# Reordering one tile's stages on three engines: the attention output's normalisation behind the first row maximum, the second half of gate and up between the two groups of transposes

## What was changed

Only the order of steps, and three waits, are changed; no operation is added, removed or resized. The mask product in `scores` has full height in both kernels.

- DVE: in even sections `shift` moves from behind top(0) to behind `result`, so that `out_natural` stands directly behind the first row maximum; `residual` follows `shift`. In odd sections `shift` stays, and `norm_stats` moves from ahead of out_t to behind `result`.
- PE: `gate_up(1)` moves between shifted_t(0) and shifted_t(1). `out_natural` moves forward: ahead of scores(t,1) in even sections, ahead of inputs_t in odd ones. `project_v` (even) moves behind scores(t+1,0). values(1) comes before values(0), and each half has its own waits.
- POOL: `quantise` moves ahead of add_bias (even) and first_norm (odd). In the diff quantise_hidden and split_qk stand behind them as before; the even section has first_norm written last, but `norm` is never true there.
- ACT: before it copies the attention output it waits for both halves of `values`.

```diff
--- before.py
+++ after.py
@@ -479,10 +479,9 @@
                     last.then_inc(p_tr[half], 1)
 
                 def values(c, half):
-                    if half == 0:
-                        pe.wait_ge(v_ok, c.even + 2)
-                        if c.projects:
-                            pe.wait_ge(q_cp if c.s == 0 else k_cp, c.pair(0))
+                    pe.wait_ge(v_ok, c.even + 2)
+                    if c.projects:
+                        pe.wait_ge(q_cp if c.s == 0 else k_cp, c.pair(0))
                     pe.wait_ge(p_ok[half], c.tile(0))
                     for n in range(HPC * half, HPC * (half + 1)):
                         g, j = n // 4, n % 4
@@ -594,38 +593,72 @@
                     last.then_inc(xq_tr, 1)
 
                 def body(c):
-                    if c.ffn:
-                        quant_t(c)
-                    if c.attn:
-                        scores(c.t, 1)
-                    if c.projects:
-                        inputs_t(c)
-                    if c.outp:
-                        out_natural(c)
-                    if c.down:
-                        hidden_t(c)
-                    if c.outp:
-                        out_t(c)
-                    if c.down:
-                        down(c)
-                    if c.ffn:
-                        gate_up(c, 0)
-                    if c.outp:
-                        out_proj(c)
-                    if c.projects:
-                        project_qk(c)
-                    if c.attn:
-                        shifted_t(c, 0)
-                        shifted_t(c, 1)
-                    if c.ffn:
-                        gate_up(c, 1)
-                    if c.projects and c.s == 0:
-                        project_v(c)
-                    if c.ahead:
-                        scores(c.t + 1, 0)
-                    if c.attn:
-                        values(c, 0)
-                        values(c, 1)
+                    if c.s == 0:
+                        if c.ffn:
+                            quant_t(c)
+                        if c.outp:
+                            out_natural(c)
+                        if c.attn:
+                            scores(c.t, 1)
+                        if c.projects:
+                            inputs_t(c)
+                        if c.down:
+                            hidden_t(c)
+                        if c.outp:
+                            out_t(c)
+                        if c.down:
+                            down(c)
+                        if c.ffn:
+                            gate_up(c, 0)
+                        if c.outp:
+                            out_proj(c)
+                        if c.projects:
+                            project_qk(c)
+                        if c.attn:
+                            shifted_t(c, 0)
+                        if c.ffn:
+                            gate_up(c, 1)
+                        if c.attn:
+                            shifted_t(c, 1)
+                        if c.ahead:
+                            scores(c.t + 1, 0)
+                        if c.projects:
+                            project_v(c)
+                        if c.attn:
+                            values(c, 1)
+                            values(c, 0)
+                    else:
+                        if c.ffn:
+                            quant_t(c)
+                        if c.attn:
+                            scores(c.t, 1)
+                        if c.outp:
+                            out_natural(c)
+                        if c.projects:
+                            inputs_t(c)
+                        if c.down:
+                            hidden_t(c)
+                        if c.outp:
+                            out_t(c)
+                        if c.down:
+                            down(c)
+                        if c.ffn:
+                            gate_up(c, 0)
+                        if c.outp:
+                            out_proj(c)
+                        if c.projects:
+                            project_qk(c)
+                        if c.attn:
+                            shifted_t(c, 0)
+                        if c.ffn:
+                            gate_up(c, 1)
+                        if c.attn:
+                            shifted_t(c, 1)
+                        if c.ahead:
+                            scores(c.t + 1, 0)
+                        if c.attn:
+                            values(c, 1)
+                            values(c, 0)
 
                 walk(pe, body)
 
@@ -676,6 +709,7 @@
                     nc.scalar.activation(h_t[:, :], T16, ACT.Copy, bias=-ROUND16).then_inc(ht_ok, 1)
 
                 def values(c):
+                    act.wait_ge(pv_mm[0], c.tile(0))
                     act.wait_ge(pv_mm[1], c.tile(0))
                     wait(act, on_tr, c.tile(1))
                     nc.scalar.copy(o_raw[:, :], B6).then_inc(o_ok, 1)
@@ -832,30 +866,57 @@
                     nc.vector.tensor_scalar(ln1[:, :, 1], mv1[:, :, 1], LN_EPS, None, ALU.add).then_inc(ln1_sm, 2)
 
                 def body(c):
-                    if c.attn:
-                        top(c, 0)
-                        shift(c)
-                    if c.outp:
-                        out_natural(c)
-                    if c.attn:
-                        top(c, 1)
-                    if c.norm:
-                        norm_stats(c)
-                    if c.outp:
-                        out_t(c)
-                    if c.down:
-                        result(c)
-                    if c.outp:
-                        residual(c)
-                    if c.ffn:
-                        gated(c, 0)
-                    if c.norm:
-                        first_norm(c)
-                    if c.outp:
-                        row_scales(c)
-                    if c.ffn:
-                        gated(c, 1)
-                        hidden_scales(c)
+                    if c.s == 0:
+                        if c.attn:
+                            top(c, 0)
+                        if c.outp:
+                            out_natural(c)
+                        if c.attn:
+                            top(c, 1)
+                        if c.outp:
+                            out_t(c)
+                        if c.down:
+                            result(c)
+                        if c.attn:
+                            shift(c)
+                        if c.outp:
+                            residual(c)
+                        if c.norm:
+                            norm_stats(c)
+                        if c.ffn:
+                            gated(c, 0)
+                        if c.norm:
+                            first_norm(c)
+                        if c.outp:
+                            row_scales(c)
+                        if c.ffn:
+                            gated(c, 1)
+                            hidden_scales(c)
+                    else:
+                        if c.attn:
+                            top(c, 0)
+                            shift(c)
+                        if c.outp:
+                            out_natural(c)
+                        if c.attn:
+                            top(c, 1)
+                        if c.outp:
+                            out_t(c)
+                        if c.down:
+                            result(c)
+                        if c.norm:
+                            norm_stats(c)
+                        if c.outp:
+                            residual(c)
+                        if c.ffn:
+                            gated(c, 0)
+                        if c.norm:
+                            first_norm(c)
+                        if c.outp:
+                            row_scales(c)
+                        if c.ffn:
+                            gated(c, 1)
+                            hidden_scales(c)
 
                 walk(dve, body)
 
@@ -937,20 +998,32 @@
                     split(whole[:, :], [dst[:, n].rearrange("p c s q -> p (c s q)") for n in (HI, LO)], hi_ok, lo_ok, c)
 
                 def body(c):
-                    if c.projects:
-                        split_inputs(c)
-                    if c.outp:
-                        centre(c)
-                    if c.norm:
-                        first_norm(c)
-                    if c.projects and c.s == 0:
-                        add_bias(c)
-                    if c.outp:
-                        quantise(c)
-                    if c.ffn:
-                        quantise_hidden(c)
-                    if c.projects:
-                        split_qk(c)
+                    if c.s == 0:
+                        if c.projects:
+                            split_inputs(c)
+                        if c.outp:
+                            centre(c)
+                            quantise(c)
+                        if c.projects:
+                            add_bias(c)
+                        if c.ffn:
```

(17 more changed lines are left out.)

## What the kernel has to compute

```python
x = x + tanh(g_xattn) * attention(layernorm(x), ctx, ctx)      # 16 heads of 16, causal softmax
x = x + tanh(g_ffn) * ffn(layernorm(x))
# ffn: bit(x, w) = act_quant(x) @ weight_quant(w).T
#   act_quant: round(x * 127 / rowmax|x|), clipped, scaled back; weight_quant: ternary weights
#   ffn(x) = bit(silu(bit(x, w_gate)) * bit(x, w_up), w_down)  # inner size 1024
```

## The kernel as it stood

| | |
|---|---|
| median of 3 runs | 1961.45 us (1960.06 to 1961.69) |
| the profiled execution | 1965.01 us, of which the traced span is 1963.3 us |
| granted TensorE clock, mean over the span | 0.979 of full speed |
| busy share of the span | PE 84%, PEld 67%, DVE 79%, ACT 61%, POOL 57% |
| DMA | 158.25 MB in 116594 packets, 49.4% of the 16 engines' time on the one hardware queue |

### Profiler output for the unedited kernel

The page is one execution under the profiler, slowest core; times in us unless marked ns, Lnnn a source line. Parts: engine busy times, 40 slices in busy tenths (PEclk is TensorE's granted clock), DMA queues, the critical chain, the costliest instruction groups (busy, mean ns, idle before and its releaser), DMA issues.

```text
span 1963.3 us, 45018 instructions
## 1 busy us (share of the span) xinstructions
PE 1642.3 (84%) x15430; PEld 1313.5 (67%) x15430; DVE 1557.3 (79%) x3481; ACT 1201.6 (61%) x2505; POOL 1126.7 (57%) x1743
## 2 busy tenths in 40 slices
PE   3788888888888888888888888888888888888884
PEld 2666666767767667766676676766776666667662
DVE  4388888888888888888888888888888888888874
ACT  2366666666666666666666666666666666666652
POOL 3456656655665665665665666556566566566531
PEclk8799999999999999999999999999999999999986
DMA  3654554545545555455455454554545545555420
GB/s 105 99 82 74 86 86 78 87 80 83 88 74 90 82 80 91 74 86 85 78 86 81 83 89 74 88 83 79 89 77 84 87 75 88 82 82 90 68 41 11
DMA packets 116594, 158.25 MB, mean 81 GB/s; under 512 B 14608, under 2 KB 66960, under 8 KB 116368
## 3 DMA queue, kind: packets, MB, share of 16 engines
q1 hardware_dynamic: 115088, 155.24, 49.4%
q10 hardware_dynamic: 1280, 0.14, 0.0%
HBM read 37.88 MB, written 16.78 MB: 28 GB/s over the span
## 4 chain that ended last, share of the span: by engine, by line
PE 39%; DVE 39%; issue 13%; ACT 5%; POOL 2%; DVEq 0%; DMA 0%; POOLq 0%; SPq 0%; ACTq 0%
PE psum L478 11%; DVE row_max L729 11%; PE psum L542 9%; PE psum L570 8%; DVE sm L798 8%; PE psum L512 5%; DVE gu L752 4%; DVE h L756 4%; ACT th L654 4%; PE psum L586 3%; DVE st L823 2%; DVE row_rcp L742 2%; DVE o_n L745 1%; DVE sm L803 1%; PE psum L502 1%
## 5 line engine op out<-in xcount | busy, mean ns | idle before, releaser
L905 POOL TENSOR_SCALAR hq<-h,sm 128x1024 f16<-128x1024 f32 x128 | 143.2, 1119 | 337.7 <-DVE sm L808 337.7
L729 DVE TENSOR_REDUCE row_max<-psum 128x8 f32<-128x1024 f32 x256 | 311.0, 1215 | 18.7 <-PE psum L470 18.2
L639 ACT ACTIVATE s_low<-psum,row_max 128x128 f32<-128x128 f32 x1024 | 278.0, 383 | 33.5 <-DVE row_max L729 33.5
L646 ACT ACTIVATE prob_t<-psum 128x1024 f32<-128x1024 f32 x256 | 261.5, 1022 | 8.9 <-PE psum L478 4.8
L752 DVE SCALAR_TENSOR_TENSOR gu<-th,psum 128x512 f32<-128x512 f32 x256 | 174.7, 682 | 111.4 <-ACT th L654 111.4
L470 PE MATMUL psum<-k_stk,q_stk 96*128 96x256 f32 x1024 | 204.6, 322 | 56.0 <-DMA q_stk<-q_t 55.9
L654 ACT ACTIVATE th<-psum,sm 128x512 f32<-128x512 f32 x256 | 182.5, 713 | 109.4 <-PE psum L570 109.4
L478 PE MATMUL psum<-ident,s_low 128*128 128x128 f32 x2048 | 245.4, 273 | 0.0
L885 POOL TENSOR_SCALAR xc<-x,ln 128x256 f32<-128x256 f32 x128 | 61.3, 479 | 306.5 <-DVE ln L777 306.5
L470 PEld LDWEIGHTS psum<-k_stk,q_stk 96*128 96x128 f32 x1024 | 154.0, 190 | 113.6 <-issue 86.0
L478 PEld LDWEIGHTS psum<-ident,s_low 128*128 128x128 f32 x2048 | 227.9, 142 | 0.0
(11 more groups left out here) (111 smaller groups left out, 3767.6 us busy)
## 6 DMA issues: line engine op xcount, KB each, us to landing
k_stk<-k_t SPq DMA_DIRECT2D x384, 128.0 KB, 4.3
q_stk<-q_t SPq DMA_DIRECT2D x192, 256.0 KB, 5.7
c_in<-in_ctx SPq DMA_DIRECT2D x64, 256.0 KB
x_in<-in_x SPq DMA_DIRECT2D x64, 256.0 KB
out<-y SPq DMA_DIRECT2D x128, 128.0 KB
g_nat<-in_L_ffn_w_gate SPq DMA_DIRECT2D x1, 1024.0 KB, 8.7
g_nat<-in_L_ffn_w_up SPq DMA_DIRECT2D x1, 1024.0 KB, 11.1
g_nat<-in_L_ffn_w_down SPq DMA_DIRECT2D x1, 1024.0 KB, 13.0
```

Of the source, the lines that this page charges most:

```text
L639: last = nc.scalar.activation(s_low[:, HPC + n, :], S_B[1][:, n * P:(n + 1) * P], ACT.Identity, bias=row_max[:, HPC + n:HPC + n + 1])
L646: nc.scalar.activation(prob_t[:, HPC * half:HPC * (half + 1), :].rearrange("p h k -> p (h k)"), S_B[half], ACT.Exp).then_inc(p_ok[half], 1)
L729: nc.vector.tensor_reduce(out=row_max[:, HPC * half:HPC * (half + 1)], in_=S_B[half].rearrange("p (h k) -> p h k", k=P), axis=AX.X, op=ALU ...
```

## Forecast, written ahead of the run

The bound was taken as a chain of waits alternating between PE and DVE. The pair falls from 28.99 to 28.72 us; taken as 0.25 saved, times 63, 16 us, giving 1945.5 us, range 1920 to 1977.

## Measured

Run time went down by 1.3%.

| | before | after |
|---|---|---|
| median | 1961.57 us (4 runs) | 1936.56 us (1935.46 to 1937.48, 4 runs) |
| traced span | 1963.3 us | 1934.6 us |
| ratio | | 0.9873, 95% interval 0.9856 to 0.989 |

The change makes the kernel 25 us faster. The forecast was 16 us (1945.5), with a range of 1920 to 1977.

A forecast was written before the change was run, and what follows sets the result against it.

The forecast's parts named there:

- The back half: From residual's start (r) to the next top(0): earlier gate_up(1) gains 0.19 us, not 0.87, ending at r + 7.88.
- the 0.7 that I had named as a sign: On PE: a wait for h of some 0.7 us in each section would show the forecast right.
- The round through the queries' copy: Sets the pair: copy's products 11.94 us after odd top(0), then 0.63, 1.02, 7.25 and 7.88, making 28.72 us.
- even front: Even section, from quant_t's start (u) to residual's start: 7.25 us, before 7.33.
- T_e: Start of the even section's top(0), 14.61 us after the odd one's (T_o); claimed not to enter the pair's time.
- Odd front: Odd section, from quant_t's start (u) to residual's start: 6.59 us.
- "Hidden" edits: DVE's moved norm_stats and shift fit into waits ahead of residual, and POOL's reorder adds no wait: cost about nothing.
- The tie that I read for shift: DVE, even section: shift ends at down + 2.78 less 0.09, residual due at down + 2.69; cost at most 0.1 us.
- The port rule: Rival: DVE's hidden_scales waits for POOL over a shared port, 0.3 to 0.7 us a pair, 1965 to 1990 us; chance 0.03.
- first rival: Queries' copy not in the way: 28.3 to 28.6 us a pair, 1917 to 1936 us; chance 0.21, extreme included.
- The extreme of that rival: PE never late, both fronts set by DVE: 27.7 us a pair, about 1880 us; chance 0.04.

The follow-up runs named there:

- gate_late: The changed kernel with gate_up(1) on PE put back behind both groups of transposes: 1959.42 us.
- gate_only: The kernel before with one edit, gate_up(1) between shifted_t(0) and shifted_t(1) on PE: 1933.67 us.
- q_early: The changed kernel with split_qk ahead of add_bias and quantise_hidden on POOL in even sections, issuing the queries' copy earlier: 1913.66 us.
- store_first: The changed kernel with the store of y ahead of the queries' copy on SP in odd sections, delaying the copy: 2177.99 us.
- both: The changed kernel with the edits of on_late and q_early together: 1898.85 us.
- on_late: The changed kernel with PE's out_natural put back behind scores and inputs_t in both sections: 1898.40 us.
- split_first: The kernel both, with hidden_t ahead of out_natural and inputs_t in odd sections, and split_qk also ahead of quantise in even ones: 1876.66 us.

## Afterwards

### Why the prediction was right

- **The back half** held to 0.02 us: r + 7.86 against r + 7.88, and the gain is 0.21 of the 0.87 that the move seems to offer, because gate_up(1) waits for gated(0). gate_late and gate_only show it from both sides. PE's wait for `h` shows as 0.48 us a section and not as the 0.7 that I had named as a sign: the record of eight transposes is 1.04 us long, while I had counted 0.87 from start to start.
- **The round through the queries' copy** held as a sum. Its steps, forecast and median after: copy 11.94 and 12.02, to values and quant_t 1.65 and 1.65, back half 7.88 and 7.86, even front 7.25 and 7.12. That T_e does not enter is borne out too: T_e - T_o came out 0.3 us shorter than my 14.61 and the even section 0.2 longer than my 14.1, and the sum did not move with it; in gate_late the odd section shortened by another 0.14 and the even one took it back. q_early and store_first show from both sides that the copy binds: without its wait the pair is 0.42 us shorter, and a copy 2.1 us later makes it 2.09 longer.
- **The mis-sized terms.** Even front: scores behind out_natural take 0.90 us to inputs_t, not 1.03 (1008.39 to 1009.29); the 1.15 of quant_t and scores in the rows of before held more than its shares. Odd front: 6.41 instead of 6.59, mostly by the same, off the round. Per pair 0.32 instead of 0.25: 4 us. And the ends: I counted them as nothing, while the first and last pairs and the drain gave some 9 us between the two spans, over 3 of them in the two sections near the end where the clock fell in before, of which the prediction has nothing. That is 13 us more than forecast between the spans, and 9 between the medians, since the profiled execution of before lay 3.4 above its median. So the time fell inside the range by its width and not by the size of the forecast gain; the mechanism is borne out by the pair and its steps.
- **"Hidden" edits** were hidden: shift in either place 1936.6, POOL in either order 1936.6. norm_stats was hidden too, and its move even shortens the odd front by some 0.2, which the copy's wait takes back here. The tie that I read for shift (down + 2.69 to down + 2.78) was real: in the changed kernel residual starts at down + 2.70 right behind shift.
- **The port rule** (rival 4) found nothing: from gate_up(1) to the next top(0), with hidden_scales in it, it is 5.13 us in the table (T - r less g - r) before and after. But the changed kernel hardly tests it: none of hidden_scales' 256 one-column `tensor_scalar` operations (L837, L842) lies inside first_norm or add_bias there. In the kernel **both**, 124 of the 256 lie wholly inside one, and all 256 take 212 to 215 ns:

```profile
1003.95 1.43 POOL L931 TENSOR_TENSOR xb<-x_in,bo_eff 128x256 f32<-128x256 f32 x2
1004.31 0.21 DVE L837 TENSOR_SCALAR sm<-sm 128x1 f32<-128x1 f32 x1
```

- **What the prediction missed** is in its first rival. It had the even front as a fixed term of 7.25 and looked at out_natural's wait only as a risk. Read the other way, the same rows say that this move is a loss: out_natural starts at u + 0.78 (as forecast) with the hidden row's whole chain behind it, for a step that DVE needs only at T + 1.25. on_late, forecast to 2 us by that walk, shows that the change holds a gain of one edit (28 us alone), and that its early out_natural gives back all that the other edits add to it (gate_only 1933.7, the change 1936.6, the change without the early out_natural 1898.4). Of the other edits' 35 us, shift's move holds 19 (run), and norm_stats' move some 13 of the other 16 (0.21 us a pair, read from the traces). The extreme of that rival, 27.7 us a pair and about 1880 us, is what split_first then measured (27.71, 1876.7), with edits of its own. The sum was right to 0.07 us a pair; which parts of it were gains and which were losses was not said.

What stays open: how much of the first and last pairs' 6 us belongs to which edit, and how much of it another execution of before would show, as the clock's two falls near its end are seen in one profile only.

### What to carry to other kernels

In a pipeline of engines with written orders, write the period as a round: start at one event, go through whoever is waited for last at each meeting point, and come back to the same event one period later. An edit is worth its saving only if it shortens a step of the round, and only down to the next round, so count the next one before adding two gains (both gained nothing on on_late). A step moved forward on an engine that works in order makes everything queued behind it late by the wait that it meets: move it no further than its consumer needs, and undo each part of a bundle alone before believing in it.

### What the runs showed of the hardware

PE's granted clock can fall from 2.4 to 1.2 GHz in the middle of a busy kernel, behind waits of some two microseconds. In the profiles of before, after and on_late, with waits for the queries' copy of 0.3 to 1.2 us, it was 1.00 in every 100 us from 200 to 1800 us. In gate_late, with waits of 1.2 to 2.1 us, it fell three times between 300 and 1500 us, behind waits of 1.75, 1.83 and 2.09 us; behind one of 1.77 us it didn't. In store_first, with waits of 2.6 us and more, it fell so often that the mean came to 0.916, yet behind six such waits in a row it stayed at 1.00. So longer waits go with more falls, but the length of this one wait doesn't settle it, and no run here shows what else does. A fall can cost more than its wait (in gate_late 4.1, 3.1 and 1.9 us for the section behind those of 1.75, 1.83 and 2.09), and run times scatter where it comes often: 17 us over ten runs of gate_late and 24 over four of store_first, where the other changed kernels stay within 5.

The Trainium skill, TensorE: Matmul & The Clock Gate, "Part 1: The HAM clock gate", says that the default state is throttled and that activity releases the throttle. The rows agree: in gate_late the clock was 0.50 from 674 to 682 us, 0.78 from 682 to 686 and 1.00 from 686 on, with PE busy for 11.2 of the 12 us up to 686.
